# A graph attention kernel: layer two's gather, softmax and sums made one stage

## The diff under test

Layer two's three stages become one, `second_layer`. GpSimd gathers as before. The other engines go through one list of 60 iterations written out: the softmax is done by eleven groups of steps (five steps each, the last ones of 4, 3 and 2), as a running maximum and running sums with a carry from group to group, in a fused loop with the messages, scans, norms and rows of the steps, which run eight iterations behind their gather (`LAG`). The norm, ELU line and residual change engine: the line goes to ScalarE, the residual is summed by TensorE in PSUM from a copy of the target rows that the dense stage now stores turned. The final rows are written in place by one operation. Layer one's loop keeps its operations; their order changes: TensorE turns messages of step k, and centres step k-1 behind it, where it centred step k; the features, variance and ELU rows lie one step further behind. The diff, cut:

```diff
+GROUPS = (5, 5, 5, 5, 5, 5, 5, 5, 4, 3, 2)
+assert sum(GROUPS) == STEPS
+GROUP_END = [sum(GROUPS[:_g + 1]) for _g in range(len(GROUPS))]
+ROWS = 4 * max(GROUPS)
+LAG = 8
+FRESH, PREFRESH, LAST, MORE, ADD, LOOP = range(1, 7)
...
         end_phase()
         v.att = sb("att", [P, TILES, 8])
-        softmax(nc, sb, sem, bank, v, 1)
+        softmax(nc, sb, sem, bank, v)
         end_phase()
         aggregate1(nc, sb, sem, bank, w, vec, v)
         end_phase()
-        v.adc = sb("adc", [RQ, 2, 256])
-        gather2(nc, sb, sem, bank, w, vec, v)
-        end_phase()
-        softmax(nc, sb, sem, bank, v, 2)
...
         v.x1r = v.xw[:, :, 0:C]
-        aggregate2(nc, sb, sem, bank, w, vec, v)
...
                     if s.runs():
-                        after_apart(sp, s_xe[s.odd], 128 * s.half + 128, v.s_passed)
-                        for h in range(2):
-                            sp.dma_start(v.xd_d[:, bass.ds(4 * s.k, 4), :].rearrange("p (c h) f -> p h c f", h=2)[:, h],
-                                         xe[s.odd][:, 2 * h:2 * h + 2, ROW:ROW + C]).then_inc(s_xd[s.odd], 16)
+                        after_apart(sp, s_eT, s.k + 1, v.s_passed)
+                        sp.dma_start(v.xd_d[bass.ds(s.k, 1)].rearrange("k h f n -> f (k h) n"),
...
+                        after(act, s_xd, 16 * s.k)
...
-                    variance(nc, pe, s.back(1), bank, w, a, s_sq, s_ln, s_var)
+                    variance(nc, pe, s.back(2), bank, w, a, s_sq, s_ln, s_var)
                     message_turn(nc, pe, s, bank, msg, v, s_msg, s_run, s_fp)
-                    centre_halves(nc, pe, s, bank, w, run, s_run, s_u, s_h)
-                    features(s.back(2))
+                    features(s.back(3))
+                    centre_halves(nc, pe, s.back(1), bank, w, run, s_run, s_u, s_h)
...
                             bank[5 + s.odd][:, 0:264].rearrange("p (c h n) -> p c h n", c=2, h=2), ACT.Copy).then_inc(s_xc, 1)
 
                 def body(s):
+                    norm_scale(nc, act, s.back(2), bank, b, vec(EPS), s_g, s_e, s_var, s_ln, s_rs)
+                    features(s.back(3))
                     squares(nc, act, s.back(1), bank, a, v.b1c, s_h, s_y, s_sq)
                     elu_exp(nc, act, s.back(2), a, b, vec(G1), vec(BE1), s_u, s_e)
-                    features(s.back(3))
-                    norm_scale(nc, act, s.back(1), bank, b, vec(EPS), s_g, s_e, s_var, s_ln, s_rs)
                 run_steps(act, body, 3)
...
                                 ).to_broadcast([P, 8, HEADS, C // HEADS]), ALU.mult).then_inc(s_both, 1)
 
                 def body(s):
+                    elu_rows(nc, dve, s.back(3), a, g, yT, s_e, s_g, s_y, s_xp)
                     messages(s)
                     message_sum(nc, dve, s, both, msg, s_both, s_fp, s_msg)
+                    segment_scan(nc, dve, s.back(1), bank, keep, run, s_keep, s_fp, s_h, s_run)
+                    norm_apply(nc, dve, s.back(2), bank, b, v.b1c, s_rs, s_u)
                     elu_line(nc, dve, s.back(2), b, g, vec(G1), v.be1p, s_u, s_y, s_g)
-                    elu_rows(nc, dve, s.back(2), a, g, yT, s_e, s_g, s_y, s_xp)
-                    segment_scan(nc, dve, s, bank, keep, run, s_keep, s_fp, s_h, s_run)
-                    norm_apply(nc, dve, s.back(1), bank, b, v.b1c, s_rs, s_u)
-                run_steps(dve, body, 2)
...
-                pool.wait_ge(s_ga, 16 * TILES)
+                for i in range(len(GROUPS)):
+                    t0, t1, n = span(i)
+                    for t in range(t0, t1):
+                        pool.indirect_dma_start(v.xw[:, t, 0:ROW2], None, v.y_table,
...
+                def logits(i):
...
+                    nc.tensor.matmul(chain[0:n, 0:P], v.xw[:, t0:t1, C], v.ident, start=True, stop=False)
+                    nc.tensor.matmul(chain[0:n, 0:P], v.ident[0:n, 0:n], gr[0:n, 3 + ADD, :], start=False, stop=True
+                                     ).then_inc(s_e, 1)
...
+                def residual_rows(k):
...
+                        to = bank[5 + k % 2]
+                        for c in range(2):
+                            cut = slice(c * P, (c + 1) * P)
+                            nc.tensor.matmul(to[:, cut], xd[k % 2][:, cut], w("cbd"), start=True, stop=False)
+                            t = nc.tensor.matmul(to[:, cut], zT[k % 2][:, cut], w("cbd"), start=False, stop=True)
+                        t.then_inc(s_cp, 1)
...
+                for m in range(ends):
+                    now, before = starting(m), starting(m - 1)
+                    if now is not None:
+                        logits(now)
+                    variances(m - LAG - 2)
+                    turn_messages(m - LAG)
+                    residual_rows(m - LAG - 3)
+                    centre(m - LAG - 1)
+                    if now is not None:
+                        turn_tops(now)
+                        carried_tops(now)
+                    if before is not None:
+                        turn_sums(before)
+                        carried_sums(before)
+                        turn_weights(before)
+
...
+                def line(k):
+                    if 0 <= k < STEPS:
+                        act.wait_ge(s_u, k + 1)
+                        after(act, s_y, k - 1)
+                        nc.scalar.activation(g[k % 2][:, :], b[k % 2][:, :], ACT.Identity, bias=v.be2p, scale=vec(G2)
+                                             ).then_inc(s_g, 1)
...
+                for m in range(ends):
+                    now, before = starting(m), starting(m - 1)
+                    norm_scale(nc, act, step(m - LAG - 2), bank, b, vec(EPS), s_g, s_ee, s_var, s_ln, s_rs)
+                    final_squares(m - LAG - 3)
+                    squares(nc, act, step(m - LAG - 1), bank, a, v.b2c_dense, s_h, s_y, s_sq)
+                    line(m - LAG - 2)
+                    elu_exp(nc, act, step(m - LAG - 2), a, b, vec(G2), vec(BE2), s_u, s_ee)
+                    final_log(nc, act, step(m - LAG - 3), ssum, logs, vec(EPS), s_red, s_sf, s_lf)
+                    final_exp(nc, act, step(m - LAG - 3), logs, scale, s_lf, s_x1, s_sf)
+                    if now is not None:
+                        weights_exp(now)
+                    if before is not None:
+                        weights_copy(before)
...
+                def largest(i):
+
+                    t0, t1, n = span(i)
+                    e, x = gr[0:n, SC, :], top[0:n, :]
+                    dve.wait_ge(s_e, i + 1)
+                    then(nc.vector.tensor_scalar(part[0:n, :], chain[0:n, 0:P], SLOPE, None, ALU.mult))
+                    then(nc.vector.tensor_tensor(e, part[0:n, :], chain[0:n, 0:P], ALU.max))
+                    then(nc.vector.tensor_tensor(part[0:n, :], e, gr[0:n, 3 + LOOP, :], ALU.max))
+                    nc.vector.tensor_tensor_scan(x, gr[0:n, 3 + FRESH, :], part[0:n, :], -BIG, ALU.add, ALU.max).then_inc(s_top, 1)
+
+                def largest_carry(i):
+                    t0, t1, n = span(i)
+                    dve.wait_ge(s_topt, i + 1)
+                    nc.vector.tensor_tensor_scan(topc[:, t0 + 1:t1 + 1], outer[:, t0:t1], chain[0:1, 128:128 + n],
+                                                 topc[:, t0:t0 + 1], ALU.add, ALU.max).then_inc(s_topc, 1)
+
+                def differences(i):
+
+                    t0, t1, n = span(i)
+                    dve.wait_ge(s_topb, i + 1)
+                    nc.vector.tensor_copy(most[0:n, 0:1], chain[0:n, 160:161])
+                    then(nc.vector.tensor_scalar(gr[0:n, PFC, :], gr[0:n, 3 + PREFRESH, :], chain[0:n, 160:161], None, ALU.add))
+                    then(nc.vector.tensor_tensor(most[0:n, 1:P + 1], gr[0:n, PFC, :], top[0:n, :], ALU.max))
+                    then(nc.vector.tensor_tensor(gr[0:n, KIN, :], gr[0:n, 3 + FRESH, :], most[0:n, 0:P], ALU.add))
+                    nc.vector.tensor_tensor(gr[0:n, 0:4, :], gr[0:n, 0:4, :],
+                                            most[0:n, 1:P + 1].unsqueeze(1).to_broadcast([n, 4, P]), ALU.subtract
+                                            ).then_inc(s_diff, 1)
+
+                def sums(i):
+                    t0, t1, n = span(i)
+                    dve.wait_ge(s_ex, i + 1)
+                    then(nc.vector.tensor_tensor_scan(den[0:n, :], gr[0:n, KIN, :], gr[0:n, SC, :], 0.0, ALU.mult, ALU.add))
+                    nc.vector.scalar_tensor_tensor(out=part[0:n, :], in0=gr[0:n, SELF, :], scalar=SM_EPS, in1=den[0:n, :],
+                                                   op0=ALU.add, op1=ALU.add).then_inc(s_den, 1)
+
+                def sums_carry(i):
+                    t0, t1, n = span(i)
+                    dve.wait_ge(s_dent, i + 1)
+                    nc.vector.tensor_copy(inv[0:1, 0:n], chain[0:1, 192:192 + n])
+                    then(nc.vector.tensor_copy(inv[0:1, 32:32 + n], chain[0:1, 224:224 + n]))
+                    nc.vector.tensor_tensor_scan(denc[:, t0 + 1:t1 + 1], inv[0:1, 0:n], inv[0:1, 32:32 + n],
```

(220 more changed lines are left out.)

213 lines of the change are left out of this document (96 added, 117 removed).

## The program it belongs to

```python
xw = (x @ W).reshape(n, heads, out_c)
e = leaky_relu(asrc[s] + adst[d], 0.2)     # edges and one loop per node
m = segment_max(e, d); ex = exp(e - m[d]); denom = segment_sum(ex, d)
msg = xw[s] * (ex / (denom[d] + SM_EPS))[:, :, None]
out = segment_sum(msg, d) + b
z = elu(layer_norm(out, g, b))             # both layers; then x = layernorm(x + z)
```

## Where the time went without the edit

| stretch (us from the start) | stage | TensorE busy | VectorE busy | GpSimd busy | granted clock |
|---|---|---|---|---|---|
| 0 to 830 | dense stage | 684.15 | 695.88 | 528.51 | 0.95 |
| 846 to 1140 | layer one's sums | 216.90 | 158.27 | 200.68 | 0.56 |
| 1150 to 1408 | layer two's gather | 1.64 | 5.23 | 185.53 | 0.50 |
| 1430 to 1692 | layer two's sums | 192.67 | 230.21 | 0.00 | 0.77 |
| 1700 to 2216 | third sum | 219.50 | 235.32 | 387.97 | 0.50 |

### Its profile

One profiled execution on the slowest core, in us unless ns is written; L12 is line 12 of the kernel. 1 busy time (PEld: TensorE's weight loads), 2 busy tenths in 40 slices (PEclk: granted clock), 3 DMA queues, 4 the chain that ended last, 5 costly groups with the idle time before them and its releaser, 6 DMA issues. The chain is left out here.

```text
span 2216.3 us, 29180 instructions
## 1 busy us (share of the span) xinstructions
PE 1332.0 (60%) x5777; PEld 904.3 (41%) x5777; DVE 1346.6 (61%) x2743; ACT 939.8 (42%) x2027; POOL 1305.9 (59%) x1279
## 2 busy tenths in 40 slices
PE   3999999999999617777730000177775444444442
PEld 2565566666656404455520000055453333333332
DVE  2799999989999675555520000389996544444443
ACT  1888888888888503333310000045553111111110
POOL 3677777777777204666657777100002777777776
PEclk8999999999999855555555555578876555555555
DMA  2455555565555521111101111022332222222221
GB/s 76 127 176 175 173 178 181 177 174 172 178 172 176 184 72 27 40 42 42 42 22 28 27 26 28 20 67 78 78 77 65 43 46 50 49 48 51 50 49 33
DMA packets 220028, 194.89 MB, mean 88 GB/s; under 512 B 134417, under 2 KB 145549, under 8 KB 219882
## 3 DMA queue, kind: packets, MB, share of 16 engines
q1 hardware_dynamic: 182362, 157.65, 23.7%
q0 software_dynamic: 37632, 36.89, 8.4%
HBM read 92.16 MB, written 111.09 MB: 92 GB/s over the span
## 5 line engine op out<-in xcount | busy, mean ns | idle before, releaser
L1586 POOL DMA_INDIRECT gx_a<-x_table,isrc_a x196 | 188.5, 962 | 357.8 <-DMA isrc_a<-srcx 298.4
L1141 POOL DMA_INDIRECT y_table<-xw,lasti x196 | 202.0, 1031 | 184.4 <-ACT xw L1172 131.7
L1228 PE MATMUL bank<-wts,msg_a 128*64 128x128 f32 x588 | 144.4, 397 | 269.2 <-DVE msg_a L1713 249.5
L627 POOL DMA_INDIRECT xe<-xs,isrc x196 | 205.2, 1047 | 122.9 <-issue 48.0
L1240 DVE TENSOR_TENSOR_SCAN run_a<-keep_a,run_a,bank 64x512 f32<-64x512 f32 x144 | 182.9, 1270 | 122.2 <-PE bank L1228 96.7
L627 POOL DMA_INDIRECT xe<-xt,idst x196 | 200.3, 1022 | 65.5 <-issue 65.5
L1596 POOL DMA_INDIRECT out<-orow_a,ilast_a x196 | 201.4, 1027 | 60.6 <-issue 56.5
L1318 POOL DMA_INDIRECT xw<-y_table,srci x196 | 185.5, 947 | 72.1 <-issue 62.4
L661 PE MATMUL bank<-a,wts 128*128 128x512 f32 x392 | 209.4, 616 | 22.5 <-ACT b L749 18.8
L1228 PEld LDWEIGHTS bank<-wts,msg_a 128*64 128x64 f32 x588 | 84.8, 159 | 322.5 <-issue 279.2
L829 DVE SCALAR_TENSOR_TENSOR b<-bank,col,b 128x512 f32<-128x512 f32 x196 | 145.9, 744 | 37.3 <-ACT b L755 36.1
(11 more groups left out here) (205 smaller groups left out, 3379.0 us busy)
## 6 DMA issues: line engine op xcount, KB each, us to landing
y_table<-yrow SPq DMA_DIRECT2D x98, 268.0 KB, 2.5
xT<-x SPq DMA_DIRECT2D x49, 512.0 KB
out<-orow SPq DMA_DIRECT2D x98, 256.0 KB
x_table<-x1row SPq DMA_DIRECT2D x98, 256.0 KB, 5.4
keep_a<-same_d SPq DMA_DIRECT2D x147, 128.0 KB
xd_d<-xe SPq DMA_DIRECT2D x98, 64.0 KB
ea_s<-ea SPq DMA_DIRECT2D x1, 6272.0 KB, 21.6
xd_a<-xd_d SPq DMA_DIRECT2D x49, 128.0 KB, 2.1
```

The source lines that it names most:

```text
L627: pool.indirect_dma_start(xe[s.odd][:, t, n * ROW:(n + 1) * ROW], None, rows, bass.IndirectOffsetOnAxis(ap=i[s.odd][:, t:t + 1], axis=0)). ...
L1141: pool.indirect_dma_start(v.y_table, bass.IndirectOffsetOnAxis(ap=v.lasti[:, t:t + 1], axis=0), v.xw[:, t, ROW2:2 * ROW2], None, bounds_ch ...
L1228: z = nc.tensor.transpose(bank[s.odd][0:C, t * P:(t + 1) * P], msg[s.odd][:, t, :], v.ident)
L1586: pool.indirect_dma_start(gx[s.odd][:, t, :], None, v.x1_table, bass.IndirectOffsetOnAxis(ap=isrc[s.odd][:, t:t + 1], axis=0)).then_inc(s_ ...
```

## Timing with the edit

Run time stayed within half a per cent, up by 0.27%.

The changed kernel takes 2223.85 us (median of 20 runs, 2217.45 to 2232.8) against 2217.86 us for the kernel before (20 runs, 2216.28 to 2220.31): ratio 1.0027, 95% interval 1.0018 to 1.0035. It is slower, by about 6 us. The profiled execution of after took 2223.91 us, its span is 2221.9 us.

What follows compares the result with a forecast made beforehand. Layer two's serial loop sets the end, the gather's 258 us a floor: 350 us of iterations, eleven groups at about 5, 70 for filling, first gather and draining, 475 for 545; layer one 10 more. Expected 2160 us, between 2060 and 2225.

Steps and rivals of the forecast that it cites:

- the list of the ring: Layer two's merged loop: operations from elu rows to final rows follow one another serially, 7.6 us per full iteration.
- The stage's forecast: Layer two from gather start to last kept rows: 475 us for 545, 70 less.
- the 72.1 us called issue: Layer two's gather, bound by GpSimd: 185.5 us busy plus 72.1 us of issue.
- a ring through queues kept in order: Layer two's new loop: each operation follows the one before through in-order queues, so iterations look serial and set the end.
- The groups' cost: Layer two's merged loop: eleven softmax groups add about 5 us each at the loop's ends.
- 6.4 to 6.9 us a step and 10 us more in all: Layer one's loop: variance and scan hidden, but 2.7 us of work put ahead of each turn.
- 6.37 us, read from one step: Layer one's loop before the change: 6.37 us per step, 5.1 of it between one scan's end and the next scan.
- the strongest way to slower: Clock stays at 0.5, iterations 9 us, groups 6, layer one loses 25 us: 2245 us; slower overall had 0.13.

## Afterwards

### Why the prediction was wrong

The forecast was 2160 us, a gain of about 60 us; the kernel became 6 us slower.

**The main cause: the merged loop is a ring of 9.8 us per step, and a load that was thought of as nobody's concern closes it.** The steps took 5.14 us before. Merging brought the first messages to 38 us behind the first gather, from 280 us, but from there to the last kept rows it took 491 us where it had taken 261: the longer steps use up nearly all that the merging hides, and the stage went from 541.3 to 528.8 us. The segment scan now needs a keep row (the factors by which it carries the running sum on or resets it) that the softmax of its group has written to DRAM. The row's load stands in SyncE's queue behind the store of finished rows, and that store waits for the final rows, one of the last operations of the iteration. So each iteration paid for the store's wait, two issues and a landing of 2.9 us before its scan could begin. With that one load moved ahead of the store the kernel took 2161.35 us, 62.5 us less and 2.6% faster than before, and the scans' wait for the row fell from 118.9 to 2.5 us. The gather itself is not what holds the ring: an iteration 230 us behind the last gather still took 9.74 us.

**The step that failed** is the list of the ring: "elu rows, message sum, turn, residual rows, centring, squares, line, exponential, logarithm, scale and final rows each follow the one before", with 7.6 us for it. It named three engines kept in order and left out the fourth queue, SyncE's, whose list in this loop is the store of the finished rows, the load of the target rows and the load of the keep row. An iteration without group work measured 9.74 us. With the load moved it measured 7.02 us, so the ring that was named was there and its price was a little high; it was just not the longer one. Of the 2.72 us between them 1.88 are the way to centring, which no longer waits for the row, and 0.84 are centring itself, which took 2.10 us at a granted clock of 0.50 behind a pause of TensorE and 1.26 us at 0.91 without one. The stage's forecast was 475 us; with the load moved it took 461 us (1174.9 to 1636.1 us). That the kernel with the load moved comes within 2 us of the 2160 us forecast is in part luck: the stage was 14 us better than forecast, and layer one's loop lost 20 us for 10. One reading was loose, and nothing hangs on it: the 72.1 us called issue are all of GpSimd's idle time before the gather's operations, 62.4 of it issue.

**That the operations form a ring through queues kept in order was right.** With the load moved, putting two short operations of ScalarE ahead of the squares took another 37.7 us (2123.65 us), though neither is longer than 0.28 us: they no longer stand between centring and the final rows.

**The groups' cost, 5 us each at the loop's ends, was about right once visible.** Five iterations of the loop with the load moved take some 41 us, 6 us over five plain ones of 7.02. In the kernel as changed most of that lay under the wait for the row (scans 9.82 us apart on average, 9.74 us without group work), which is why the load's move won 1.43 us on average and not the 2.7 us of a plain iteration.

**Layer one: the mechanism was right, the size was half.** Squares, exponential, ELU rows, messages and sum were said to come ahead of each turn, for 6.4 to 6.9 us a step and 10 us more in all; the loop lost 20.4 us in the trace. With the order put back alone the kernel took 2204.27 us, 19.6 us less. The new step, 6.67 us, lies in the range. But the forecast took 6.37 us, read from one step, for all steps of before. Their average is 6.09 us: nine of the last 45 took 5.2 to 5.4 us, with 0.63 to 0.65 of the clock granted, and the new order, granted 0.50, has no such steps. Over these 45 steps 0.30 us each, 13.5 us, are the order at the same clock, and some 11 us are the faster steps that are gone; a start 4.5 us shorter gives part of it back.

**The clock, named as the strongest way to slower, had a share.** The loop was granted 0.57 where layer two's sums had 0.78 before; 0.57 lies between the two levels, 1.2 GHz most of the time. With the load moved and two matmuls per iteration that nothing reads, put where TensorE sat idle, the grant rose from 0.65 to 0.82 and the kernel took 2122.04 us, 39.3 us less than with the load moved alone. The forecast had put 9 us per iteration down to a clock of 0.5 alone, and that was wrong: moving the load took the plain iteration from 9.74 to 7.02 us, and of the 2.72 us only the 0.84 of centring go with the clock.

The Trainium skill, "DMA: Bandwidth & Descriptors", section "Anatomy of one DMA — SWDGE (gpsimd) path", says that DMA engines do not wait on semaphores, and that "any semaphore wait happens on the issuing sequencer before dispatch". That section is about DMAs that GpSimd issues; this trace agrees for SyncE's queue: the load of the keep row, whose own data had gone to DRAM with a store issued at 1623.64 us, was issued at 1651.82 us, 1.04 us behind a store of finished rows that had been held until 1650.78 us.

The Trainium skill, "TensorE: Matmul & The Clock Gate", section "Part 1: The HAM clock gate (the "warmup" mystery)", says that "the default state is throttled, and activity releases the throttle". The runs agree: two added matmuls per iteration, in idle time, were the only change in the kernel between a grant of 0.65 and one of 0.82.

### What to carry to other kernels

When stages are merged into one loop of in-order queues, draw the ring of one iteration over every queue, the one that only issues loads and stores included: a load behind a store that waits for the end of an iteration makes the next iteration wait for a DMA. Issue loads that the next iteration needs ahead of stores, and place short operations that release the next iteration ahead of the long ones that do not. A wait that leaves TensorE idle can cost a second time, in the clock of the matmuls behind it. A hidden stage of 250 us is worth next to nothing when the 49 steps that hide it grow from 5.14 to 9.8 us each.

### What the runs showed of the hardware that was not expected

Two matmuls per iteration whose result nobody reads made a kernel 39.3 us faster, with the granted clock of its loop at 0.82 for 0.65; the four turns of a plain iteration took 0.63 us for 1.06. The load of one keep row from DRAM, copied to 64 partitions (128 KB by the profile), took 2.7 us at least from issue to landing and 2.9 us in the median. A pause of 1.81 us ahead of centring went with a granted clock of 0.50 for it, 2.10 us; without a pause it was granted 0.91 and took 1.26 us.
